# Unread products in TensorE's waits of a fused four-layer perceiver kernel

## The chip, the cores and the metric

One core of a Trainium2 chip runs the whole program. The metric is device time in microseconds for one execution. Three runs of the kernel before were timed; their median is the time before.

## The reference

Sixteen sequences of 64 latents with 128 features (`x`, 16 x 64 x 128) pass through four layers; each layer adds a cross attention to a context of 1601 rows (16 x 1601 x 128), a self attention or recurrence, and a feed-forward part, each on a layer norm of the state:

```
x = x + L0_xattn(norm(x), ctx)            # differential attention, 16 heads
x = x + L0_attn(norm(x))                  # 16 heads of 8, rotated
x = x + L0_ffn(norm(x))                   # 4 experts, 2 chosen, silu
x = x + L1_xattn(ctx, norm(x), mask)      # 8 heads of 64, normed keys
x = x + L1_attn(norm(x))                  # diagonal recurrence
x = x + L1_ffn(norm(x))                   # 8 experts, relu
x = x + L2_xattn(norm(x), ctx)            # one head
x = x + L2_attn(norm(x))                  # causal, rotated
x = x + L2_ffn(norm(x))                   # 8 experts, gelu
x = x + L3_xattn(norm(x), ctx, mask)      # 16 heads of 64
x = x + L3_attn(norm(x))                  # causal, 32 largest scores
x = x + L3_ffn(norm(x))                   # quantised weight and low-rank part
```

## The kernel before, in words

The kernel packs two sequences into one tile of 128 rows, a "pair", and handles two pairs (four sequences) at a time. The loop in `program` runs four times; one iteration takes the stages one after another. Each stage is a block: every engine has its own list of instructions, engines wait for one another by semaphores, and all engines meet at the end of the block.

The stages of one iteration, with the function and the name used in this document:

- c0: `cross0`, once for each pair; long
- a0: `self_attention` (not causal), for both pairs; short
- m0: `experts`, 4 experts; PE works through expert products (L1331 up, L1352 down)
- c1: `cross1`, both pairs, long; it ends in a block of its own, from L2063, that projects and norms its result
- rc: `recurrence`, both pairs; short
- m1: `experts`, 8 experts
- x2: `cross2`, which is `fold_queries` (L2189) and then `attend` with two units
- a2: `self_attention`, causal
- m2: `experts`, 8 experts
- c3: `cross3`, once for each pair: `fold_queries` and then `attend` with 16 units
- a3: `self_attention_top`, causal, which picks scores with DVE's MAX8 and MATCH_REPLACE8 (L1234, L1241)
- qf: `quantised`, then the store of the result and a restart of the semaphores

Nearly every stage begins with `LayerNorm`: DVE takes statistics (L195, L199, L201), POOL a power (L211), DVE forms the normed rows (L204), PE turns them (L218, `on_tensor`), ACT moves the result out of PSUM (L225), and only then can PE do the first products of the stage. PE has nothing to do until L204. In `attend`, PE makes the scores of unit 0 (L272), and must then wait until DVE has read them (L343 or L347) before it writes the scores of unit 1. In `self_attention`, between the scores (L889) and the turning of the exponentials (L898), PE waits for DVE (L977, L978) and ACT (L923). The weighing is L906, with 32 small products. In `recurrence`, the two projections (L2119, L2120) are followed by DVE's and ACT's scan until L2123.

`M.psA` to `M.psD` are four PSUM banks, `M.psS` four more. `M.w("ident")` is the 128 x 128 identity in float32. A float32 product of this kernel is two PE instructions (with a weight load each); a transpose is one.

Of the kernel before, what the change touches and what calls it, by code (L numbers as in the profile page):

```python
# [178 lines left out]
ONLY0 = 4 * (4 * 3 * P)  # L179


class LayerNorm:


# [26 lines left out]
        pool.tensor_tensor(M.stat[:, 9 * n:10 * n], M.stat[:, 8 * n:9 * n], M.w("neg_half")[:, 0:n],  # L211
                           ALU.pow).then_inc(self.rstd.sem, 1)

    def on_tensor(self, pe):
        M = self.M
        for i, k in enumerate(self.ks):
            pe.wait_ge(self.normed.sem, self.normed.at(i + 1))
            mm = pe.transpose(M.psA[:, i * P:(i + 1) * P], M.XN(k), M.w("ident"))  # L218
        mm.then_inc(self.turned.sem, 1)
        pe.wait_ge(self.moved.sem, self.moved.at(1))  # L220
# [16 lines left out]
def attend(nc, M, *, units, parts, keys, values, bufs, pt, consume, bias=None, keep=None, scale=1.0, first=None, load=None):  # L237
# [18 lines left out]
    with nc.Block(no_gpsimd_drain=True) as block:  # L256
# [5 lines left out]
        @block.tensor  # L262
        def _(pe):
            def score(u):
                if first is not None:
                    first(pe, u, "cols")
                if u >= 1:
                    pe.wait_ge(used.sem, used.at(u))
                for r, queries, b in parts(u):
                    for a in range(0, S, 512):  # L270
                        m = min(512, S - a)
                        mm = pe.matmul(M.psS[r, a:a + m], queries, keys(b, a, m), start=True, stop=True)  # L272
                mm.then_inc(scores.sem, 1)

            def turn(u):
                pe.wait_ge(weights.sem, weights.at(u + 1))
                for c, js in enumerate(chunks):
                    g = u * NC + c
                    if g >= 3:
                        pe.wait_ge(moved.sem, moved.at(g - 2))  # L280
                    for i, j in enumerate(js):
                        a, m = tiles[j]
                        mm = pe.transpose(banks[g % 3][0:m, i * P:(i + 1) * P], buf(u)[:, a:a + m], M.w("ident"))  # L283
                    mm.then_inc(turned.sem, 1)

            def weigh(u):
                if first is not None:
                    first(pe, u, "rows")
                if u >= 1:
                    pe.wait_ge(consumed.sem, consumed.at(u))  # L290
                of = parts(u)
                for n, (r, _, b) in enumerate(of):
                    for c, js in enumerate(chunks):
                        if n == 0:
                            pe.wait_ge(moved.sem, moved.at(u * NC + c + 1))
                        for j in js:
                            m = tiles[j][1]
                            mm = pe.matmul(M.psD[:, r], values(b, j), pt[0:m, j * P + r.start:j * P + r.stop],  # L298
                                           start=(j == 0), stop=(j == len(tiles) - 1))
                mm.then_inc(weighed.sem, 1)  # L300

            for u in range(units + 2):
                if u < units:
                    score(u)
                if u >= 2:
                    weigh(u - 2)
                if 1 <= u <= units:
                    turn(u - 1)
# [103 lines left out]
def cross0(nc, M, k, places, load_cols):  # L412
# [74 lines left out]
    with nc.Block(no_gpsimd_drain=True) as block:  # L487
# [22 lines left out]
        def _(pe):  # L510
# [75 lines left out]
                return pe.matmul(dst, L[b], M.w("same_token"), start=True, stop=True)  # L586

            project_keys(0)
            norm.on_tensor(pe)
            pe.matmul(M.psD[:, 0:P], M.w("x0_wq"), M.XNT(k), start=True, stop=True).then_inc(q_done.sem, 1)  # L590
            project_keys(1)
            pe.wait_ge(placed.sem, placed.at(16))
# [233 lines left out]
def self_attention(nc, M, n, *, rope, biased, causal, scale, load=None):  # L826
# [29 lines left out]
    with nc.Block(no_gpsimd_drain=True) as block:  # L856
# [6 lines left out]
        def _(pe):  # L863
            if causal:
                for g in range(4):
                    pe.matmul(ps[:, 8 * g:8 * (g + 1), :], M.w("ident"),
                              M.w("causal").unsqueeze(1).broadcast_to((P, 8, T)), start=True, stop=False,
                              skip_group_check=True)
            norm.on_tensor(pe)
            names = ["wq", "wk", "wq_turned", "wk_turned"]  # L870
            for i, name in enumerate(names):
                bank = [M.psA, M.psC][i // 2]
# [10 lines left out]
            for k in BOTH:  # L883
                for i in range(4):
                    for b in range(2):
                        t = k * P + b * T
                        for g in range(4):
                            d = slice(32 * g, 32 * (g + 1))
                            mm = pe.matmul(ps5[b * T:(b + 1) * T, g, k, i, :], qb[d, i, t:t + T], k_[d, t:t + T],  # L889
                                           start=not causal, stop=True, skip_group_check=True)  # L890
            mm.then_inc(scored.sem, 1)
            for f in range(2):
                pe.wait_ge(expd.sem, expd.at(f + 1))
                if f == 0:
# [125 lines left out]
def self_attention_top(nc, M, n, *, scale, top, load):  # L1020
# [38 lines left out]
    with nc.Block(no_gpsimd_drain=True) as block:  # L1059
# [5 lines left out]
        def _(pe):  # L1065
            for b, hh, r in quarters:
                for g in range(2):
# [2 lines left out]
                    pe.matmul(psL[r, g], M.w("ident")[:, 0:HALF],  # L1070
                              M.w("causal")[:, 0:HALF].unsqueeze(1).broadcast_to((P, 8, HALF)),
                              start=True, stop=False, skip_group_check=True)
            norm.on_tensor(pe)
            for i, name in enumerate(("wq", "wk")):
                mm = pe.matmul(M.psA[:, 2 * P * i:2 * P * (i + 1)], M.w(pre + name), M.xnT[:, :], start=True, stop=True)
            mm.then_inc(proj.sem, 1)
# [31 lines left out]
            for k in BOTH:  # L1108
                for c in range(2):
                    mm = pe.matmul(outL[k][:, c], ptL[:, (2 * k + c) * P:(2 * k + c + 1) * P], vL[k][:, c], start=True,  # L1110
                                   stop=True)
            mm.then_inc(weighed.sem, 1)
            for k in BOTH:
                for g in range(2):
                    pe.wait_ge(chosen.sem, chosen.at(2 * k + g + 1))
# [401 lines left out]
def cross1(nc, M, batch_seen, weights, load_rows):  # L1517
# [540 lines left out]
    with nc.Block(no_gpsimd_drain=True) as block:  # L2058
        @block.tensor
        def _(pe):  # L2060
            for k in BOTH:
                for h in range(8):
                    mm = pe.matmul(M.psA[:, k * P:(k + 1) * P], UT[k][:, h, :], M.w("x1_vo")[:, P * h:P * (h + 1)],  # L2063
                                   start=(h == 0), stop=(h == 7))
            mm.then_inc(done.sem, 1)

        @block.vector
        def _(dve):
# [30 lines left out]
def recurrence(nc, M, load):  # L2099
# [7 lines left out]
    with nc.Block(no_gpsimd_drain=True) as block:  # L2107
# [9 lines left out]
        def _(pe):  # L2117
            norm.on_tensor(pe)
            pe.matmul(M.psA[:, 0:N], M.w("rc_wd"), M.xnT[:, :], start=True, stop=True)  # L2119
            pe.matmul(M.psA[:, N:2 * N], M.w("rc_wi"), M.xnT[:, :], start=True, stop=True).then_inc(proj.sem, 1)  # L2120
            for k in BOTH:
                pe.wait_ge(scanned.sem, scanned.at(2 * (k + 1)))
                mm = pe.transpose(M.psB[:, k * P:(k + 1) * P], out[:, k * P:(k + 1) * P], M.w("ident"))  # L2123
# [339 lines left out]
def store_pairs(nc, M, i, out):  # L2463
    stored, loaded = M.count("pair_stored"), M.count("pair_loaded")
    with nc.Block(no_gpsimd_drain=True) as block:
        @block.sync
        def _(sp):
            for k in BOTH:
                sp.dma_start(out[bass.ds(2 * i + k, 1)].rearrange("o t d -> (o t) d"), M.X(k)).then_inc(stored.sem, 16)
            sp.wait_ge(stored.sem, stored.at(32))  # L2470
            sp.wait_ge(loaded.sem, loaded.at(16 * PAIR_LOADS))
    stored.passed(32)
    loaded.passed(16 * PAIR_LOADS)

# [186 lines left out]
```

## Time and profile before

| | us |
|---|---|
| median of 3 runs | 4481.7 (4477.15 to 4491.81) |
| the profiled execution | 4482.94 |
| its span, first to last instruction | 4481.1 |
| PE busy | 3508.7 |
| DVE busy | 2752.9 |
| ACT busy | 2155.2 |
| POOL busy | 1095.5 |

The span is what lies between the first and the last instruction of the core; the profiled execution's own time is 1.8 us more. The profile also has, for every stretch, the TensorE clock that was granted, as a share of full speed: 1.00 is 2.4 GHz and 0.50 is 1.2 GHz. The second iteration, whose rows are shown below, runs from about 1180 to 2282 us.

### The profile page before, as it was taken

What the parts mean: (1) busy time and instruction counts of PE and PEld (TensorE: products, weight loads), DVE (VectorE), ACT (ScalarE), POOL (GpSimd) and SP (SyncE); (2) the same over time, 40 slices, a digit from 0 to 9 for tenths busy, and PEclk for the clock granted to TensorE, in tenths of its full rate; (3) what the DMA queues carried; (4) which work ended last, traced back from release to release, by engine and by line L of the source; (5) the groups of instructions that cost most, each with busy time, mean ns of one, the idle gap of its engine ahead of it and who ended that gap; (6) DMA issues with size and microseconds to landing.
All of it is one profiled execution on the core that took longest, in us unless ns stands there. A gap on an engine that the chain in (4) does not pass through costs nothing. (4 is left out here: it accounts for less than half of the span.)

```text
span 4481.1 us, 67732 instructions
## 1 busy us (share of the span) xinstructions
PE 3508.7 (78%) x24980; PEld 2513.5 (56%) x25068; DVE 2752.9 (61%) x6745; ACT 2155.2 (48%) x4166; POOL 1095.5 (24%) x693
## 2 busy tenths in 40 slices
PE   4776897899477698799857769889976767987996
PEld 3444565777345355577634536667754453566774
DVE  2886653466787664356678666436667866633665
ACT  2773652333476464244357546324436745632432
POOL 1553530000244453000035355100004525510000
PEclk9998998899798899899979889989988988998997
DMA  6550011011244002000144200300015510020001
GB/s 206 71 90 10 19 47 68 4 34 31 37 69 77 11 19 98 15 12 26 32 63 62 59 19 12 112 1 19 19 32 74 70 41 17 19 105 5 16 19 32
DMA packets 108118, 198.67 MB, mean 44 GB/s; under 512 B 9442, under 2 KB 84108, under 8 KB 105868
## 3 DMA queue, kind: packets, MB, share of 16 engines
q1 hardware_dynamic: 107788, 194.25, 19.5%
q8 instruction: 210, 3.44, 0.3%
q14 instruction: 120, 0.98, 0.1%
HBM read 141.23 MB, written 0.52 MB: 32 GB/s over the span
## 5 line engine op out<-in xcount | busy, mean ns | idle before, releaser
L211 POOL TENSOR_TENSOR stat<-stat,weights 128x2 f32<-128x2 f32 (+1 forms) x56 | 36.8, 656 | 2290.4 <-DVE stat L201 2168.9
L701 POOL TENSOR_TENSOR arena<-arena 128x1601 f32<-128x1601 f32 x120 | 431.8, 3599 | 318.1 <-DVE arena L746 318.1
L733 DVE TENSOR_SCALAR_CACHE_REDUCE arena<-scores_banks 128x1024 f32<-128x1024 f32 (+1 forms) x512 | 486.4, 987 | 36.6 <-PE scores_banks L544 35.9
L644 ACT ACTIVATE arena<-arena,small 128x1601 f32<-128x1601 f32 x256 | 418.8, 1636 | 131.8 <-DVE small L736 128.4
L1813 POOL TENSOR_TENSOR row_numbers<-row_numbers,weights 128x8 f32<-128x8 f32 (+1 forms) x224 | 377.7, 1687 | 416.2 <-DVE row_numbers L1860 413.6
L272 PE MATMUL scores_banks<-ctx_cols,arena 128*128 128x512 f32 (+3 forms) x1088 | 412.3, 528 | 37.7 <-PEq L2169 21.8
L298 PE MATMUL bank_d<-arena,ctx_rows 128*128 128x128 f32 (+3 forms) x3536 | 423.0, 277 | 4.3 <-DVE arena L2259 4.3
L298 PEld LDWEIGHTS bank_d<-arena,ctx_rows 128*128 128x128 f32 (+1 forms) x3536 | 405.3, 192 | 5.8 <-DVE arena L2259 5.8
L272 PEld LDWEIGHTS scores_banks<-ctx_cols,arena 128*128 128x128 f32 (+1 forms) x1088 | 197.5, 193 | 252.0 <-issue 233.5
L544 PE MATMUL scores_banks<-arena,weights 128*128 128x512 bf16 (+1 forms) x936 | 241.7, 343 | 123.2 <-DVE arena L733 80.0
L1859 DVE TENSOR_REDUCE row_numbers<-weights 128x8 f32<-128x512 f32 (+1 forms) x224 | 153.1, 683 | 213.5 <-ACT weights L1738 160.9
L314 ACT ACTIVATE arena<-arena,small 128x1601 f32<-128x1601 f32 x136 | 222.5, 1636 | 107.0 <-DVE small L349 106.4
L343 DVE TENSOR_TENSOR arena<-scores_banks,arena 128x1601 f32<-128x1601 f32 x128 | 232.9, 1819 | 49.5 <-PE scores_banks L272 49.5
L345 DVE CUSTOM_DVE_ANT_0 arena<-arena 128x1601 f32<-128x1601 f32 x128 | 234.1, 1829 | 4.4
L1668 PE MATMUL bank_d<-arena,weights 128*128 128x128 f32 (+2 forms) x1792 | 225.5, 280 | 13.9 <-DVE small L1910 6.7
L1668 PEld LDWEIGHTS bank_d<-arena,weights 128*128 128x128 f32 (+2 forms) x1792 | 209.6, 191 | 37.7 <-DVE small L1910 21.4
L544 PEld LDWEIGHTS scores_banks<-arena,weights 128*128 128x128 bf16 x1024 | 67.8, 99 | 274.3 <-DVE arena L733 193.7
L225 ACT ACTIVATE x_normed_T<-bank_a 128x256 f32<-128x256 f32 (+1 forms) x52 | 18.2, 351 | 393.2 <-PE bank_a L218 393.2
L324 ACT ACTIVATE arena<-bank_a 128x512 f32<-128x512 f32 (+1 forms) x188 | 95.7, 509 | 164.8 <-PE bank_a L283 164.8
L353 DVE RECIPROCAL small<-small 128x1 f32<-128x1 f32 x136 | 22.3, 164 | 248.2 <-ACT arena L314 248.2
L324 ACT ACTIVATE arena<-bank_b 128x512 f32<-128x512 f32 (+1 forms) x180 | 93.4, 519 | 157.9 <-PE bank_b L283 157.9
L324 ACT ACTIVATE arena<-bank_c 128x512 f32<-128x512 f32 (+1 forms) x176 | 92.5, 525 | 146.3 <-PE bank_c L283 146.3
(438 smaller groups left out, 7859.4 us busy)
## 6 DMA issues: line engine op xcount, KB each, us to landing
arena<-weights SPq DMA_DIRECT2D x256, 150.1 KB, 4.5
weights<-in_weights SPq DMA_DIRECT2D x8, 4096.0 KB, 12.7
ctx_cols<-in_ctxT SPq DMA_DIRECT2D x34, 800.5 KB, 7.3
ctx_rows<-in_ctx SPq DMA_DIRECT2D x34, 768.0 KB
arena<-weights SPq DMA_DIRECT2D x128, 100.1 KB, 4.6
arena<-in_experts SPq DMA_DIRECT2D x4, 3072.0 KB, 10.1
weights<-in_weights SPq DMA_DIRECT2D x1, 11791.0 KB, 43.2
arena<-in_ctxT SPq DMA_DIRECT2D x8, 800.5 KB
```

Source lines behind the costliest of these rows:

```text
L272: mm = pe.matmul(M.psS[r, a:a + m], queries, keys(b, a, m), start=True, stop=True)
L298: mm = pe.matmul(M.psD[:, r], values(b, j), pt[0:m, j * P + r.start:j * P + r.stop], start=(j == 0), stop=(j == len(tiles) - 1))
L314: act.activation(buf(u), buf(u), ACT.Exp, bias=col(0, u), scale=scale, accum_out=col(1, u)).then_inc(probs.sem, 1)
L324: act.activation(pt[0:m, js[0] * P:(js[-1] + 1) * P], banks[g % 3][0:m, 0:len(js) * P], ACT.Copy).then_inc(moved.sem, 1)
L343: dve.tensor_tensor(buf(u), ps, keep(u), ALU.mult).then_inc(used.sem, 1)
L345: link(dve.tensor_tensor_reduce(buf(u), buf(u), bias(u), 1.0, -3e38, ALU.add, ALU.max, col(2, u)))
L544: mm = pe.matmul(M.psS[:, a:e], unit_queries(u)[:, P * s:P * (s + 1)], stack(u)[:, a:e], start=True, stop=True)
L644: act.activation(buf(u, s), buf(u, s), ACT.Exp, bias=negmax_col(u, s), accum_out=first_total(u) if s == 0 else second_total(u)).then_inc(p ...
L701: pool.tensor_tensor(buf(u, 0), buf(u, 0), buf(u, 1), ALU.add).then_inc(weights.sem, 1)
L733: dve.tensor_scalar(buf(u, s)[:, a:e], M.psS[:, a:e], 1.0, None, ALU.mult, ALU.max, accum_out=max_col(u, s, p)).then_inc(used.sem, 1)
L1668: mm = pe.matmul(M.psD[:, 0:P], rows[0:m, b % 3, j, :], pt[0:m, j * P:(j + 1) * P], start=(j == 0), stop=(j == NK - 1))
L1813: pool.tensor_tensor(stat_cols(n, 1)[0:m], stat_cols(n, 0)[0:m], half[0:m, 0:8], ALU.pow).then_inc(rn.sem, 1)
```

## The change

A helper issues n products of the identity with the identity into a bank that nobody reads before it is written anew. It waits for nothing and signals nothing. It is called, each iteration:

- 6 products ahead of the turning of the norm, in a0, m0, rc, m1, x2, m2, both c3 and qf (not in c0, a2 and a3, where PE has work ahead of the norm);
- 7 after the scores of unit 0 in `attend` (x2 and both c3), and 7 after the scores in a0 and a2;
- 14 in a3 after the first weighing (L1110), 8 after c1's last projection (L2063), 9 after rc's projections, 10 in the block that stores.

```diff
+def keep_busy(pe, M, bank, n):
+
+    for _ in range(n):
+        pe.matmul(bank[:, 0:P], M.w("ident"), M.w("ident"), start=True, stop=True)
...
@@ LayerNorm
-    def on_tensor(self, pe):
+    def on_tensor(self, pe, busy=6):
         M = self.M
+        keep_busy(pe, M, M.psA, busy)
...
@@ attend
                 if u < units:
                     score(u)
+                if u == 0:
+                    keep_busy(pe, M, M.psD, 7)
...
@@ cross0, and the same in self_attention_top
-            norm.on_tensor(pe)
+            norm.on_tensor(pe, busy=0)
...
@@ self_attention
-            norm.on_tensor(pe)
+            norm.on_tensor(pe, busy=0 if causal else 6)
...
             mm.then_inc(scored.sem, 1)
+            keep_busy(pe, M, M.psD, 7)
...
@@ self_attention_top
             mm.then_inc(weighed.sem, 1)
+            keep_busy(pe, M, M.psA, 14)
...
@@ cross1, last block
             mm.then_inc(done.sem, 1)
+            keep_busy(pe, M, M.psC, 8)
...
@@ recurrence
             pe.matmul(M.psA[:, N:2 * N], M.w("rc_wi"), M.xnT[:, :], start=True, stop=True).then_inc(proj.sem, 1)
+            keep_busy(pe, M, M.psC, 9)
...
@@ store_pairs
             sp.wait_ge(loaded.sem, loaded.at(16 * PAIR_LOADS))
+
+        @block.tensor
+        def _(pe):
+            keep_busy(pe, M, M.psD, 10)
```

## Rows read from the trace of the kernel before

**Rows 1.** The page: busy time by engine, and the granted clock in 40 slices

```profile
PE 3508.7 (78%) x24980; PEld 2513.5 (56%) x25068; DVE 2752.9 (61%) x6745; ACT 2155.2 (48%) x4166; POOL 1095.5 (24%) x693
...
PEclk9998998899798899899979889989988988998997
```

**Rows 2.** The cores: span, mean granted clock

```profile
core 0: 4481.1 us, clock 0.906
```

**Rows 3.** Stretches: length, busy PE, PEld, DVE, ACT, POOL, then clock, DMA, GB/s

```profile
1441.50:1465.38 23.88, 18.27 (x69) 15.77 (x70) 9.55 (x35) 6.27 (x14) 0.70 (x1) 0.50 0.00 1
...
1782.82:1803.30 20.48, 8.95 (x23) 6.13 (x24) 10.46 (x44) 2.70 (x9) 1.39 (x2) 0.50 0.72 238
...
1834.02:1840.86 6.84, 4.95 (x8) 1.85 (x9) 0.60 (x2) 0.77 (x2) 0.06 (x1) 0.50 0.00 0
...
1868.16:1871.56 3.40, 3.40 (x5) 1.37 (x5) 1.40 (x7) 0.00 (x0) 0.70 (x1) 0.50 0.04 7
...
1881.82:1888.64 6.82, 3.18 (x14) 2.79 (x15) 5.63 (x6) 3.15 (x5) 0.00 (x0) 0.50 0.00 0
...
1892.06:1909.12 17.06, 11.57 (x35) 8.73 (x35) 5.79 (x31) 4.59 (x12) 0.69 (x1) 0.50 0.00 0
...
1939.84:1943.24 3.40, 3.40 (x18) 3.40 (x18) 2.66 (x3) 0.00 (x0) 0.00 (x0) 0.50 0.21 63
...
2226.56:2288.00 61.44, 20.26 (x73) 13.22 (x74) 37.22 (x243) 13.57 (x50) 1.25 (x2) 0.50 0.03 7
```

**Rows 4.** Timeline of m0's norm: start, duration, engine, [idle before]

```profile
1457.22 0.49 DVE L195 BATCH_NORM_STATS2 stat<-x_state 128x6 f32<-128x128 f32 x2 [0.38 <-PEq L856]
...
1459.01 0.60 DVE L204 TENSOR_SCALAR x_normed<-x_state,stat 128x128 f32<-128x128 f32 x2 [0.81 <-POOL stat L211]
...
1459.41 0.73 PE L218 MATMUL bank_a<-weights,x_normed 128*128 128x128 f32 x2 [3.02 <-DVE x_normed L204]
```

**Rows 5.** Timeline, PE: float32 instructions of 128 columns at full clock

```profile
1195.90 1.06 PE L531 MATMUL bank_b<-weights,ctx_cols 128*128 128x128 f32 x8
```

**Rows 6.** Timeline, PE: projections in a0 and a2, weighing in a0 twice

```profile
1429.37 2.07 PE L873 MATMUL bank_a<-x_normed_T,weights 128*128 128x256 f32 x4 [0.47 <-ACT x_normed_T L225]
...
1873.54 1.13 PE L873 MATMUL bank_a<-x_normed_T,weights 128*128 128x256 f32 x4 [0.47 <-ACT x_normed_T L225]
...
346.06 3.98 PE L906 MATMUL bank_d<-arena 128*128 128x32 f32 x32
...
1445.93 6.87 PE L906 MATMUL bank_d<-arena 128*128 128x32 f32 x32
```

**Rows 7.** Timeline, PE: where dense work begins in m0, m1, x2, m2

```profile
1461.48 9.07 PE L1331 MATMUL scores_banks<-x_normed_T,arena 128*128 128x256 f32 x32
...
1799.60 5.53 PE L1331 MATMUL scores_banks<-x_normed_T,weights 128*128 128x256 f32 x16
...
1837.87 6.13 PE L272 MATMUL scores_banks<-ctx_cols,arena 128*64 128x512 f32 x16 [0.93 <-PEq L2169]
...
1903.43 6.50 PE L1331 MATMUL scores_banks<-x_normed_T,weights 128*128 128x256 f32 x16
```

**Rows 8.** Timeline, PE: a0's turning, rc's turning, a2's mask products

```profile
1441.78 1.11 PE L898 MATMUL bank_a<-weights,arena 128*128 128x128 f32 x4 [3.66 <-ACT arena L923]
...
1793.66 0.84 PE L2123 MATMUL bank_b<-weights,arena 128*128 128x128 f32 x2 [3.73 <-DVE arena L2144]
...
1867.48 5.37 PE L866 MATMUL scores_banks<-weights 128*128 128x512 f32 x8 [0.83 <-PEq L393]
```

**Rows 9.** Timeline, PE: c3's norm, second scores and first turning

```profile
1938.91 0.33 PE L218 MATMUL bank_a<-weights,x_normed 128*128 128x128 f32 x1 [2.60 <-DVE x_normed L204]
...
1952.24 4.61 PE L272 MATMUL scores_banks<-ctx_cols,arena 128*128 128x512 f32 x8 [1.92 <-DVE arena L343]
...
1957.34 0.66 PE L283 MATMUL bank_a<-weights,arena 128*128 128x128 f32 x4 [0.49 <-DVE arena L354]
```

**Rows 10.** Timeline, PE: a3 after the first weighing

```profile
2246.22 1.12 PE L1117 MATMUL scores_banks<-weights,arena 128*128 128x128 f32 x4 [5.42 <-DVE arena L1250]
```

More of the change, by code:

```diff
@@ L1072, in _ @@
                               start=True, stop=False, skip_group_check=True)
-            norm.on_tensor(pe)
+            norm.on_tensor(pe, busy=0)
             for i, name in enumerate(("wq", "wk")):
```

## The prediction

> **What bounds the kernel.** I read the page first: PE is busy 78% of the span, DVE 61%, and the granted clock is below full in many slices [rows 1]. The line of the core gives a mean clock of 0.906 [rows 2]. The clock has two levels, 1.2 and 2.4 GHz, so 2 x (1 - 0.906) = 19% of 4481 us, some 840 us, ran at the lower one. The question is which of that time PE spends working while the others wait. So next I asked for stretches with edges where the clock turned [rows 3]. The reader is to see that the low stretches are the short stages, where PE is busy 44% (1782.82 to 1803.30: 8.95 of 20.48 us) or 33% (the last row). In these stages one engine works at a time: DVE, POOL, DVE, PE, ACT, PE in a norm, so what PE does there is on the path, and twice as slow.
>
> Then I read timelines around each call of the helper. The wait ahead of a turning in m0 [rows 4]: the stage begins at 1457.22, the turning at 1459.41, 2.19 us later. The same chain stands ahead of the other norms for both pairs. PE had been idle 3.02 us, so 0.83 of it lies before the stage begins; c3's norm, for one pair, shows 2.60 [rows 9], by the same count 1.8 from the stage's start.
>
> **What a product costs.** Eight instructions of 128 columns took 1.06 us at full clock [rows 5], 0.13 each. At the low clock the weighing's instructions took 6.87 / 32 = 0.215 each [rows 6]. A product has two: 0.25 us or 0.43 us. Six are 1.6 or 2.6 us against a wait of 2.19, so 0.4 us late at the low clock, 0.6 with a first weight load, and hidden at the high one. Seven in a0 and a2 (1.8 or 3.0) fit the wait of 3.66 [rows 8]; seven in c3 fit 1.92 [rows 9] only at the high clock, and hardly; nine in rc (2.3 or 3.9) against 3.73 [rows 8]. That is 130 products an iteration, 32 to 56 us of PE's time, nearly all in idle time.
>
> **Do such products raise the clock?** Rows 3 show it rising at 1871.56 after 3.40 us in which PE ran nothing but L866 [rows 8], whose weights are the same identity. Busy PE alone isn't enough: it stayed low from 1441.50 to 1461 with the 6.87 us of L906 at full occupancy, but only 32 columns each [rows 3, 6]. The added ones have 128 columns.
>
> A rule speaks against part of it. The row first: from 1881.82 to 1888.64 PE ran the last scores and then only transposes (L898), busy 3.18 us, and the clock rose at 1888.64 [rows 3]. The Trainium skill, "TensorE: Matmul & The Clock Gate", Part 4, says that a transpose does not count as busy PE in the same way. The trace disagrees as far as it goes. Its case is a rival below.
>
> The same page, Part 1, puts what warming up costs at under 1% of a typical kernel's span, an estimate of at most 45 us here. My ceiling below is twice that; the measured durations decide, and the sum by that rule would be 4438 us or more.
>
> **The sum, an iteration.** First the ceiling, if the clock were high all through, then what I take.
>
> - a0, projections: L873's first group took 2.07 us low and 1.13 in a2 high [rows 6]; two such groups 1.8, the turning 0.3: 2.1. Long work of c0 ends just ahead, so one wait alone has to be bridged. I take 1.4.
> - a0, from the scores on: L906 took 6.87 in this iteration, 3.98 in the first [rows 6]. By the trace two of four iterations had it slow: (2.9 + 0) / 2 = 1.5, and with L898's second half (8 instructions by 0.215 - 0.13, 0.7; the first half is followed by a wait for ACT) and the output product (0.7), 3.0. L906's narrow products are likely to drop the clock again after it. I take 1.5.
> - m0: dense work starts at 1461.48 [rows 7] and the clock rose at 1465.38: half of 3.9 is 1.95, with turning (0.3) and router (0.3) 2.5. I take half, 1.2, as sparse work lies ahead.
> - rc: ceiling 1.0 (L2119 and L2120, four instructions like L873's four: 2.07 - 1.13) + 0.5 for two turnings = 1.5; I take 1.0.
> - m1: dense from 1799.60, high at 1803.30: 1.85, with turning and router 2.5. I take 1.9, since rc's nine and the norm's six stand right ahead.
> - x2: from 1837.87 to 1840.86 low, 1.5; L2189 (two such instructions) and turning 0.85: 2.35. I take 1.8.
> - a2: L898 and output 1.5. I take 0.6.
> - m2: dense from 1903.43, high at 1909.12: 2.85, its router part 0.9, less what ACT's start of the gelu then limits: 3.2. I take half, 1.6.
> - c3: 3.40 us low right at the folding, in this pair and as long in the next [rows 3]: 1.7 each, 3.4. The wait ahead is 2.60 [rows 9]. I take 2.5.
> - qf: 1.3 of ceiling; products that start low there are as likely to come late. I take 0.3.
> - c3's seven: the second scores took 4.61 us, of which at most half can go, but the turning at 1957.34 waits for DVE's L354, not for them [rows 9]: 0. If that cover were gone, 2.3 each.
> - a3's fourteen: done (3.5 to 6.0 us) before the next turning at 2246.22, which waited 5.42 [rows 10]; DVE's rounds go on long after, the clock will be low again for the last turning, and DVE sets the pace with its 37.2 of 61.4 us [rows 3]: 0, or 0.6 late at the worst.
> - The store's ten: hidden behind the store and the restart; PE idles until the next c0: 0. At the low clock 4.3 us, which could stick out by 0.4.
>
> Ceiling 23.3; taken 13.8. Against it stand norms where the products start low: three of 0.6, 1.8. That leaves 12.0 an iteration, 48 us over four.
>
> The profiled execution took 4482.9 us, the median of runs is 4481.7; 4482.9 - 48 = 4435, and I say **4434** against the median.
>
> What is late next: in m0, m1 and m2 PE stays the bound (32 instructions in m0 stand 9.07 us without a wait [rows 7]), so what is saved ahead is kept. In c3 ACT's move after L2189 comes sooner by the same 1.7. DMA moves nearly nothing in most of these stretches [rows 3].
>
> **Rivals.**
>
> - *All is won.* The clock stays high from c1's end to c3. For: the gaps left are then under 1 us. Against: L906 and the output chains. 23.3 x 4 = 93, 4390 us; up to 4405 counts here. Chance 0.10.
> - *Little is won* (no change): each stage lies on the wrong side of the turning points, and the clock rises when it did before. For: L898's and L906's stretch was 77% busy and stayed low [rows 3]; six products make a wait of 2.19 us only just full. Net under 3.4 us an iteration: 4468 to 4495. Chance 0.12.
> - *Late turnings* (slower). The clock is low where the products start and they never raise it. Place: L218. Price: 0.6 in each of the seven norms for both pairs, 1.0 in each of c3's two (2.8 against 1.8), 1.3 in x2 (seven, 3.2 against a wait like the 1.92 of rows 9), 0.4 in rc, 0.4 in the store: 8.3 us an iteration, +33, 4516 us. It decides where the stages' gain falls under 5 us an iteration against these 8.3, for then the time is above 4495. Chance 0.05.
> - *Transposes count for nothing.* Then a0's and a2's turnings cannot hold the clock: 1.5 + 0.6 lost, and m0's 1.2: 3.3 x 4 = 13, 4448 us. Chance 0.05. (This is the rule of the skill's Part 4 named above.)
> - *The forecast*, part of the stages won: 4405 to 4468. Chance 0.68.
>
> **The numbers.** A difference of 0.3% (13 us) is what a measurement of this kernel can tell. Faster by more, below 4468: 0.10 + 0.68 + 0.05 = 0.83. Within: 0.12. Slower, above 4495: 0.05. The range takes in the forecast, the transposes' case, half of the case where all is won and the edge of no change: 4397 to 4474.
>
> **What would show it.** The mean clock goes up from 0.906 to about 0.93 or 0.94, with PE's busy time at the same time changed little: products added (32 to 56 us x 4), real work shortened. L906 takes about 4 us in all four a0. In m1 and x2 the low stretch ahead of the dense part is gone. L218 starts at 2.19 us after the stage's start, or at 2.8 where the clock is low. Between 2226 and 2288 little changes but for a short high stretch after the fourteen. It is wrong if low stretches only move, for instance into the experts' first products, or if products run at 0.43 us in most norms; and if L218 comes late in most stages, it is the slower case.

## The result, and the profile after

The changed kernel takes 4464.1 us (median of 13 runs, 4458.5 to 4474.9) against 4484.2 us of the kernel before on the same chip: ratio 0.9959, 95% interval 0.9949 to 0.9969. It is faster by 0.4%, some 20 us, where 48 were forecast. The time lies in the range; the size of the gain was wrong. A ratio in this document isn't the quotient of the two medians beside it; the two can differ by up to 0.1% (here the quotient would be 0.9955).

The profiled execution is the fastest of the 13. First its page, busy time and granted clock, as [rows 1]:

```profile
PE 3609.7 (81%) x26020; PEld 2635.3 (59%) x26108; DVE 2753.0 (62%) x6745; ACT 2154.8 (48%) x4166; POOL 1095.4 (25%) x693
...
PEclk9998999999799899899989889989988988998998
```

Then its core, as [rows 2]:

```profile
core 0: 4456.4 us, clock 0.928
```

PE has 1040 instructions more, which are the products, and is busy 101 us longer; the other engines did the same work. The clock rose to 0.928: 2 x (1 - 0.928) x 4456 = 642 us at the low level instead of 842. So the mechanism is there: 200 us less at the low clock. But the gain in time was a tenth of that. The low stretches of the same iteration as in [rows 3] (columns as there):

```profile
1440.90:1451.12 10.22, 8.44 (x30) 7.22 (x30) 3.70 (x23) 2.73 (x7) 0.70 (x1) 0.50 0.00 0
1778.86:1789.05 10.19, 8.84 (x29) 7.34 (x29) 4.21 (x26) 2.48 (x9) 0.69 (x1) 0.50 0.44 129
1823.19:1826.60 3.41, 3.41 (x8) 1.03 (x8) 0.00 (x0) 0.00 (x0) 0.00 (x0) 0.50 0.00 0
1864.17:1867.58 3.41, 3.41 (x46) 3.29 (x37) 3.05 (x4) 0.24 (x1) 0.00 (x0) 0.50 0.02 5
1870.99:1888.06 17.07, 14.36 (x62) 12.97 (x62) 5.67 (x17) 2.73 (x6) 0.69 (x1) 0.50 0.00 0
1922.19:1925.59 3.40, 3.03 (x15) 2.69 (x15) 1.43 (x3) 0.28 (x1) 0.40 (x1) 0.50 0.42 121
```

Compare the length of each with busy PE. Before, the low stretches were full of waits (8.95 us busy of 20.48, 44%). Now they are shorter but full (8.84 of 10.19, 14.36 of 17.07), some of it products. Much of the low time that went lay in waits, where it had cost nothing.

Stage by stage, each measured from the POOL operation of its norm to the next such operation, the mean of four iterations in us (in the last iteration, qf is taken to the end of the span). The gains add up to 6.1 us an iteration, 24 in all, which is what lies between the two profiled executions. The last column is explained with the pairs below.

| stage | before | after | gain | forecast term | mean gain of five pairs |
|---|---|---|---|---|---|
| c0, both | 245.1 | 245.9 | -0.8 | 0 | -0.4 |
| a0 | 29.70 | 27.14 | 2.6 | 2.9 | 3.0 |
| m0 | 28.47 | 28.58 | -0.1 | 1.2 | 0.2 |
| c1 | 298.86 | 298.54 | 0.3 | 0 | -0.3 |
| rc | 10.87 | 9.73 | 1.1 | 1.0 | 0.2 |
| m1 | 37.00 | 37.75 | -0.8 | 1.9 | 1.4 |
| x2 | 35.14 | 34.68 | 0.5 | 1.8 | 1.6 |
| a2 | 29.87 | 31.39 | -1.5 | 0.6 | 1.7 |
| m2 | 39.52 | 37.19 | 2.3 | 1.6 | 0.5 |
| c3, both | 272.9 | 270.7 | 2.2 | 2.5 | -0.3 |
| a3 | 58.14 | 56.18 | 2.0 | 0 | 0.4 |
| qf and store | 14.07 | 15.91 | -1.8 | 0.3 | 0.3 (no store's ten) |

Now the rows behind some of these lines. TensorE's timeline of the norms ahead of m0 and rc and of the dense work, as [rows 4], [rows 6] and [rows 7] (L185 are the products, L225 the turning, L916 the weighing, L1342 the experts' first products, L279 the scores of x2):

```profile
1435.51 3.66 PE L916 MATMUL bank_d<-arena 128*128 128x32 f32 x32
...
1443.44 2.90 PE L185 MATMUL bank_a<-weights 128*128 128x128 f32 x12 [0.83 <-PEq L865]
1446.13 0.64 PE L225 MATMUL bank_a<-weights,x_normed 128*128 128x128 f32 x2
...
1448.11 8.67 PE L1342 MATMUL scores_banks<-x_normed_T,arena 128*128 128x256 f32 x32
...
1770.24 1.58 PE L185 MATMUL bank_a<-weights 128*128 128x128 f32 x12 [2.77 <-PEq L2069]
1772.43 0.58 PE L225 MATMUL bank_a<-weights,x_normed 128*128 128x128 f32 x2 [0.61 <-DVE x_normed L210]
...
1784.67 5.86 PE L1342 MATMUL scores_banks<-x_normed_T,weights 128*128 128x256 f32 x16
...
1822.61 6.32 PE L279 MATMUL scores_banks<-ctx_cols,arena 128*64 128x512 f32 x16 [0.92 <-PEq L2182]
...
1872.52 6.88 PE L916 MATMUL bank_d<-arena 128*128 128x32 f32 x32
```

For a2 the kernel before showed this, in the same iteration (L889 are the scores, L898 the turning of the exponentials, L906 the weighing):

```profile
1879.70 1.59 PE L889 MATMUL scores_banks<-arena 32*64 32x64 f32 x128 [3.14 <-DVE arena L955]
1885.03 1.12 PE L898 MATMUL bank_a<-weights,arena 128*128 128x128 f32 x4 [3.74 <-ACT arena L923]
...
1888.92 4.02 PE L906 MATMUL bank_d<-arena 128*128 128x32 f32 x32
```

The weighing in a0 is now fast (3.66 us, 6.87 before); the one in a2, fast before (4.02), is slow (6.88): the slow part moved. At the high clock the six products end 0.61 us before the turning is ready, which starts 2.19 us after the stage, as before. At the low clock they run 2.90 us and the turning starts 2.69 after: 0.5 late. In m0 this eats what L1342 gains (9.07 to 8.67).

The end of the iteration, all engines, first before, then after:

```profile
2275.31 0.91 SPq L2469 DMA_DIRECT2D out<-x_state  x2
2282.05 0.29 DVE L2460 COPY x_state<-arena 128x256 f32<-128x256 f32 x1 [7.22 <-issue]
```

```profile
2255.28 4.60 PE L185 MATMUL bank_d<-weights 128*128 128x128 f32 x20 [0.70 <-PEq L2303]
2255.39 0.91 SPq L2482 DMA_DIRECT2D out<-x_state  x2
2264.91 0.29 DVE L2473 COPY x_state<-arena 128x256 f32<-128x256 f32 x1 [10.01 <-issue]
```

From the store's issue to the copy of the next pair it is 6.74 us before, 9.52 now. The ten products seem to stand on the path into the restart; the first experiment tests it.

And a3, TensorE's timeline of the small score products, before, then after:

```profile
2221.25 1.36 PE L1097 MATMUL scores_banks<-arena 32*32 32x64 f32 x115
2224.41 1.35 PE L1097 MATMUL scores_banks<-arena 32*32 32x64 f32 x128 [1.81 <-issue]
2228.16 0.35 PE L1097 MATMUL scores_banks<-arena 32*32 32x32 f32 x13 [2.40 <-issue]
```

```profile
2203.16 1.84 PE L1107 MATMUL scores_banks<-arena 32*32 32x64 f32 x171
2207.30 0.92 PE L1107 MATMUL scores_banks<-arena 32*32 32x32 f32 x85 [2.29 <-issue]
```

Two waits that no semaphore explains ("issue") stand inside this stream before, one now: 17.3 us of them in the whole kernel before, 10.7 after. Nothing in the change touches these products. About 8 of the 20 us (4 x 2.0) come from there. The experiments have to say why. (They are 128 products an iteration, which are 256 instructions and as many weight loads; where an expectation below says 512 small products, it means these 512 instructions.)

### The profile page after: what moved, and what is told of

The parts are those of the page before. It is cut to its first block and busy times, and to the rows that moved or that the text cites. A ratio compares the mean times of both kernels' runs of the same rounds, so it can differ in the third digit from the quotient of the medians.

```text
span 4456.4 us, 69812 instructions
## 1 busy us (share of the span) xinstructions
PE 3609.7 (81%) x26020; PEld 2635.3 (59%) x26108; DVE 2753.0 (62%) x6745; ACT 2154.8 (48%) x4166; POOL 1095.4 (25%) x693
## 5 line engine op out<-in xcount | busy, mean ns | idle before, releaser
L279 PE MATMUL scores_banks<-ctx_cols,arena 128*128 128x512 f32 (+3 forms) x1088 | 399.9, 517 | 24.8 <-PEq L2182 21.9
L279 PEld LDWEIGHTS scores_banks<-ctx_cols,arena 128*128 128x128 f32 (+1 forms) x1088 | 192.7, 189 | 230.8 <-issue 224.8
```

## The experiments

Ratios are to the kernel before, from runs on the same chip, with their 95% interval.

**1. The parts.** Without the store's ten (the changed kernel less this block):

```
-        @block.tensor
-        def _(pe):
-            keep_busy(pe, M, M.psD, 10)
```

> The changed kernel without the ten products in the storing block. Theory A (they stick out behind the store: 4.60 us at the low clock, and the next iteration's first copy comes 9.5 us after the store's issue instead of 6.7): the stretch from qf's norm to the next c0's norm goes back from 15 to 18 us to some 15.2 in all iterations, and the kernel gains 7 to 9 us on the changed one, about 4456 us. Rival B (the ten are hidden, the longer stretch comes from something else, such as the restart or instruction fetch): no change, 4464.

4459.0 us, ratio 0.9934 (0.9918 to 0.9949). The last stage is back at 13.99 us, 1.9 less an iteration, so the ten do stick out. What they cost the kernel is 8 us by that stage, 5 by the medians and 11 by the ratios.

Only the six ahead of norms, all other `keep_busy` lines taken out:

> Only the six products ahead of the norms are left. Theory A (each stage gains or loses by where the clock's turns fall, so both kinds of products matter together): rc keeps half of its gain, m2 and c3 keep theirs where the clock stays high over the norm alone, a0 loses its 2.6 us; about 4470. Rival B (the products ahead of norms are what costs, by 0.5 us of lateness each at the low clock): slower than the kernel before, 4490 to 4500.

4472.7 us, 0.9968 (0.9955 to 0.9981), as theory A had it. The stages came out otherwise in part: rc kept nothing (10.9 us) and c3 lost 2.2 us, m2 kept 1.5.

Only those between (`busy=0` at every norm, no store's ten):

> No products ahead of norms and none at the store; those behind scores, in rc, behind cross1's projection and in a3 are left. Theory A: a0 keeps most of its 2.6 us an iteration, rc and m2 lose theirs; 4468 to 4476. Rival B (the norms' six are what costs): better than the changed kernel, about 4445 to 4455, since nothing comes late any more.

4495.2 us, 1.0018 (1.0006 to 1.0029), slower than either theory had it. So the norms' products aren't what costs; without them the others win nothing. Each half alone, 0.3% and -0.2%, doesn't add up to both together, 0.7%. A bridged wait being worth something only where the next is bridged too would explain it; but each half was tried at one place only, and the experiments below show that the place alone moves such figures, so this isn't shown. In both runs a3 is short (55.4 us), with its fourteen products and without them.

The same number of products, but with 8 columns moved:

```
-        pe.matmul(bank[:, 0:P], M.w("ident"), M.w("ident"), start=True, stop=True)
+        pe.matmul(bank[:, 0:8], M.w("ident"), M.w("ident")[:, 0:8], start=True, stop=True)
```

> The same number of products at the same places, but with 8 columns moved instead of 128, so that each takes nearly the same time at the low clock and gives PE hardly any work. It separates lateness from the clock. If the gain comes from the granted clock alone, it vanishes: mean clock 0.906 or less, a0 near 30 us and m2 near 39.5 in spite of the same number of instructions, and the time is that of the kernel before plus the lateness, 4484 to 4505. If mere occupancy of PE were what the clock follows, the clock and the stages would look as in the changed kernel, about 4464.

4512.7 us, 1.0059 (1.0041 to 1.0078). Its core, then its six products ahead of m0's norm and the turning behind them (TensorE's timeline):

```profile
core 0: 4508.1 us, clock 0.899
```

```profile
1465.05 2.70 PE L185 MATMUL bank_a<-weights 128*128 128x8 f32 x12 [0.83 <-PEq L865]
1467.60 0.67 PE L225 MATMUL bank_a<-weights,x_normed 128*128 128x128 f32 x2
```

Narrow products take nearly as long (2.70 against 2.90 us), but the clock is 0.899. The instructions are as many and stand where they stood, and a3 has its one wait as in the changed kernel (56.2 us), so neither the number of instructions nor their place accounts for the 49 us between the two kernels. What the products win, they win through the clock. Most of the 28 us above the kernel before lie in two stages: a2 (33.1 us, 29.9 before) and the last one with the store's ten (16.5, 14.1 before), 22 in all.

**2. The place of the code.** The kernel before with nothing added to the loop, only unread products in the setup, while TensorE waits for the first load. They put the loop's instructions further on in memory (100 products are 200 instructions and 200 weight loads):

```
+            pe.wait_ge(zeroed.sem, zeroed.at(1))
+            for _ in range(100):
+                pe.matmul(M.psD[:, 0:P], M.xn[:, 0:P], M.xn[:, 0:P], start=True, stop=True)
             pe.wait_ge(loaded.sem, loaded.at(32))
```

> The kernel before, with one addition: 100 products of a cleared tile, which nothing reads, ahead of the load that the setup waits for (TensorE is idle there until 44.48 us), so that in the loop no instruction is added and the loop's instructions of TensorE only lie further on in the instruction memory, about as far as in the changed kernel. Theory (the attention a3 became shorter through the place of its code, not through the clock: its 512 small products carry two waits of about 2 us that no semaphore explains, in the changed kernels one): a3 falls from 58.1 us to 55.5 to 56.5, with one such wait per iteration, the other stages stay, and the kernel takes about 4475 us, ratio 0.998. Rival (a3 gained from the clock or from the start at another time): a3 stays at 58.1 +- 0.3, two waits, ratio 1.000.

4494.5 us, 1.0015 (1.0003 to 1.0028). a3 fell to 55.9 us. TensorE's timeline of it:

```profile
2229.88 1.84 PE L1097 MATMUL scores_banks<-arena 32*32 32x64 f32 x171
2234.30 0.99 PE L1097 MATMUL scores_banks<-arena 32*32 32x32 f32 x85 [2.58 <-issue]
```

One wait, as in the changed kernel, from a shift alone: the theory holds for a3. But the kernel wasn't faster. In the profiled execution (4502.3 us, 8 above the median) c0's first stage rose by 2.2 us, a2 by 2.2, c1 by 1.1, m1 by 0.9, and the clock fell to 0.892 (0.887 to 0.899 over the twelve runs). So a second thing seems to hang on small shifts: where the low stretches fall. No theory had it, and the next runs are about it.

The same shift in the changed kernel without the store's ten:

> The changed kernel without the store's ten, with 100 unread products in the setup's wait, which shift the loop's code alone. Theory (the work is worth more than the luck of its placing): it stays faster than the kernel before and than before with the same shift (4494.5), by 15 us or more: 4455 to 4475 us. Rival (the gain of this version was the luck of its code's place and phase): 4480 us or more, within 10 us of before shifted alike.

4466.3 us, 0.9957 (0.9943 to 0.9972). Here the shift brings the second wait back, and a3 to 57.6 us:

```profile
2215.88 1.18 PE L1107 MATMUL scores_banks<-arena 32*32 32x64 f32 x99
2218.72 1.35 PE L1107 MATMUL scores_banks<-arena 32*32 32x64 f32 x128 [1.66 <-issue]
2222.19 0.46 PE L1107 MATMUL scores_banks<-arena 32*32 32x32 f32 x29 [2.12 <-issue]
```

The traces say more of these waits. The profile lists a DMA queue of kind "instruction" (q8), which moves a packet of 16 KB some 210 times in the kernel before. In a3 of the kernel before, its packets start in the windows 2221.8 to 2221.9 and 2225.5 to 2225.6 us (queue: packets, MB, share):

```profile
q8 instruction: 1, 0.02, 74.2%
q8 instruction: 1, 0.02, 74.2%
```

The two waits end at 2224.41 and 2228.16 us, 2.6 us after each. It is so everywhere: the twenty profiled executions of this document have 100 such waits, all in a3, and each ends 2.2 to 2.9 us after the start of a packet of this queue. Between two waits of one a3 stand 128 matmul instructions, in the kernel before and here.

**3. The same code, a little later.** Four chained copies on VectorE, which only delay the end of each iteration (by 1.8 us in the trace, 7 in all); first in the changed kernel without the store's ten, then in the kernel before:

```
+            for _ in range(4):
+                link(dve.tensor_copy(M.at(512, 512), M.at(0, 512)))
```

> The changed kernel without the store's ten, with four chained copies on VectorE (about 2 us) added at the end of each iteration, where they can only delay. Theory (the clock turns on a beat of its own, and the same code's stage times depend on where the beat finds them): the sum of the stages from the recurrence to c3 is not the same in the four iterations and not that of the run without the delay, by several us each way (that run showed 421 and 428 us in turn), while the delayed stage is longer by about 2 us; total between 4455 and 4475 us. Rival (the stage times follow from the code alone): 421 and 428 in turn as before, and 4 x 2 us = 8 us more, 4467 us.

4470.5 us, 0.9965 (0.9952 to 0.9977). From rc to c3 its iterations took 421.8, 428.0, 421.8 and 421.8 us; without the delay 421.5, 428.0, 421.5 and 428.2. The code is the same in each. Here are the four in the delayed kernel (stretches, columns as in [rows 3]):

```profile
681.57:1103.41 421.84, 387.01 (x2583) 312.79 (x2582) 225.40 (x397) 156.36 (x296) 4.58 (x8) 0.95 0.06 19
1777.22:2205.18 427.96, 394.47 (x2582) 316.00 (x2582) 225.39 (x397) 156.71 (x296) 4.58 (x8) 0.93 0.06 19
2879.74:3301.58 421.84, 387.02 (x2583) 312.77 (x2582) 225.39 (x397) 156.35 (x296) 4.58 (x7) 0.95 0.06 19
3975.45:4397.27 421.82, 387.03 (x2583) 312.81 (x2582) 225.40 (x397) 156.36 (x296) 4.58 (x7) 0.95 0.06 19
```

In the slower one PE's clock is 0.93 and not 0.95, and PE is busy 7.5 us longer with the same instructions; the other engines are busy as long as in the rest, and the DMA share is the same. So the 6.1 us (6.5 without the delay) are the clock's.

> The kernel before with the same four chained copies at the end of each iteration (about 2 us that only delay). Theory (where the low stretches of the clock fall follows from small shifts in time, whatever the work: moving the loop's code alone cost before 10 us net of a gain of 9 in a3): the stages' sums change by several us though no work in them does; after taking off 8 us for the copies the kernel lies anywhere in 4470 to 4500 us. Rival (before is stable, its four iterations showed the same 425.3 us from the recurrence to c3): 425.3 again in all four, and 4484 + 8 = 4492 us.

4515.8 us, 1.0074 (1.0054 to 1.0095): 34 us above the kernel before on this chip (4481.7) for a delay of 7, more than the theory had. From rc to c3 429.1, 429.1, 431.3 and 431.3 us where the kernel before had 425.3 four times. Its a2 takes 34.2 us instead of 29.9, as TensorE's timeline shows:

```profile
1889.39 1.11 PE L898 MATMUL bank_a<-weights,arena 128*128 128x128 f32 x4 [3.74 <-ACT arena L923]
...
1893.54 6.87 PE L906 MATMUL bank_d<-arena 128*128 128x32 f32 x32
```

Both are at the low clock; in the kernel before a2's weighing took 4.02 us.

**4. Pairs.** Two more shifts for both kernels, so that the change can be read at five places:

> The kernel before with 24 unread products in the setup's wait. Theory (the kernel before stands at a lucky place, its two shifted forms took 4494 and 4516 us): 4487 to 4510 us. Rival (those two were the exceptions): 4475 to 4487. A third of the theory: where a3 shows one unexplained wait it takes 55 to 56.5 us, where two, 57.5 to 58.3.

> The kernel before with 60 unread products in the setup's wait. As with 24: theory 4487 to 4510 us, rival 4475 to 4487.

> The changed kernel without the store's ten, with 24 unread products in the setup's wait. Theory (over the places of the code the products are worth about 30 us; three pairs so far gave 25, 45 and 28): 20 to 45 us below the kernel before shifted alike, 4455 to 4475. Rival (at most places they are worth under 15 us).

> The same with 60 unread products in the setup's wait: 20 to 45 us below the kernel before shifted alike, 4455 to 4475 us; rival under 15 us.

| place | before | changed, no store's ten | difference | a3, before / changed |
|---|---|---|---|---|
| as it is | 1 | 0.9934 | 0.66% | 58.1 / 56.3 |
| shift 24 | 1.0001 (0.9992 to 1.0011) | 0.9960 (0.9945 to 0.9974) | 0.41% | 56.1 / 58.2 |
| shift 60 | 1.0007 (0.9995 to 1.0018) | 0.9943 (0.9925 to 0.9962) | 0.64% | 58.3 / 56.0 |
| shift 100 | 1.0015 | 0.9957 | 0.58% | 55.9 / 57.6 |
| delayed | 1.0074 | 0.9965 | 1.09% | 58.1 / 56.4 |

The medians of the four runs, in the order of the expectations: 4491.1, 4494.5, 4473.8 and 4465.2 us, beside 4490.3 of the kernel before. The mean of the differences is 0.68%, 30 us. At 24 it is 17 us by the medians, less than the 20 to 45 expected. (The stage gains of the five pairs, in the table far above, are from one profiled execution each; at 24 these lie 43 us apart, so that pair counts for too much there.) The theory of a lucky place of the kernel before was half right: no other of its five is faster, but a shift alone costs only 0 to 0.15%, and at 24 nothing that can be told. At 24 and 100 a3 saves 2 us an iteration, 8 in all, and the kernel isn't faster, so something else took at least as much; the clock in these runs was 0.887 to 0.899, against 0.896 to 0.906 in the runs of the kernel before beside them. The last column holds over both kernels: one wait of the kind above, 55.9 to 56.4 us; two, 57.6 to 58.3 (shift 24 before has one, changed two).

**5. Four products in place of six.** `busy=4` ahead of norms, no store's ten, at three places:

> The changed kernel without the store's ten, and with four products instead of six ahead of each norm's turning. At the low clock six take 2.90 us and the turning starts 0.5 us late; four would take about 1.95 us, inside the wait of 2.2. Theory (what the norms' products cost is their lateness at the low clock, in m1, m2 and where a norm starts low): 0.5 us for each late turning comes back, two to four of them per iteration, 1 to 2 us per iteration, and the kernel takes 4451 to 4455 us, ratio 0.992. Rival (six are needed to keep the clock up through the norm's wait): more low time, 4465 us or more.

> Four products ahead of norms in place of six, no store's ten, and the four copies that delay each iteration by about 2 us. Theory (four do not hold the clock where six do): 4480 us or more, about 15 us above the same delay with six (4470.5). Rival (the 28 us that four cost were a matter of phase): 4465 to 4475 us.

> Four products ahead of norms in place of six, no store's ten, and the 100 products in the setup. Same two theories as the run with the delay: six hold the clock where four don't (15 us or more above the same shift with six), or the difference between four and six changes its sign with the code's place.

4487.2 us (1.0004, 0.9993 to 1.0015), 4486.7 (1.0011, 1.0000 to 1.0023) and 4473.4 (0.9975, 0.9960 to 0.9990), against 0.9934, 0.9965 and 0.9957 with six: slower by 0.70, 0.46 and 0.18%, of which the last can't be told from noise (7 us by the medians, where the expectation had 15). The lateness did vanish, as the theory had it. TensorE's timeline of the first of the three:

```profile
1454.92 2.05 PE L185 MATMUL bank_a<-weights 128*128 128x128 f32 x8 [0.83 <-PEq L865]
1457.11 0.73 PE L225 MATMUL bank_a<-weights,x_normed 128*128 128x128 f32 x2
...
1459.19 9.18 PE L1342 MATMUL scores_banks<-x_normed_T,arena 128*128 128x256 f32 x32
```

The turning starts 2.19 us after the products again, not 2.69, but L1342 takes 9.18 us instead of 8.67. The rival holds: six late ones do better than four punctual ones at two places, and no worse at the third.

**6. More waits filled.** Four ahead of norms, and twelve before a0's and a2's scores, fourteen in rc:

```
+            keep_busy(pe, M, M.psD, 12)
             pe.wait_ge(queries.sem, queries.at(1))
...
-            keep_busy(pe, M, M.psC, 9)
+            keep_busy(pe, M, M.psC, 14)
```

> As the run with four products ahead of each norm's turning, and two waits more filled: twelve products ahead of the wait for the queries in the latents' self-attention (TensorE idle 3.13 us there, after which the clock fell at 1864.5 us) and fourteen in place of nine in the recurrence (1.72 us idle were left, after which it fell at 1778.9). Theory (what is left of the forecast gain is missing since these waits still drop the clock, and m1, a2 and m2 then run their dense parts low): m1 falls by 1 to 2 us, a2 from 31.4 to about 29, m2 by up to 1, together 2 to 5 us per iteration, 4435 to 4448 us, ratio 0.989 to 0.991. Rival (the clock's turns follow their own beat, and what one stage gains another gives back): the sum from the recurrence to c3 stays within 1 us of the run with four products.

4491.5 us, 1.0011 (1.0002 to 1.0019). The theory failed: m1 took 37.0 us, a2 32.1, m2 39.4, and a0 even 32.4. From rc to c3 its iterations take 427.9 us in the mean, the run with four products 427.8: the rival's case.

**7. c3.** In its second stage, at shift 60, TensorE's timeline shows why its forecast gain is missing:

```profile
2064.11 1.58 PE L185 MATMUL bank_a<-weights 128*128 128x128 f32 x12 [0.70 <-PEq L402]
2065.88 0.33 PE L225 MATMUL bank_a<-weights,x_normed 128*128 128x128 f32 x1 [0.19 <-DVE x_normed L210]
2066.57 3.84 PE L2202 MATMUL scores_banks<-x_normed_T,weights 128*128 128x128 f32 x32 [0.37 <-ACT x_normed_T L232]
2072.68 4.68 PE L279 MATMUL scores_banks<-ctx_cols,arena 128*128 128x512 f32 x8 [2.27 <-PEq L2182]
```

The folding runs high (3.84 us, 5.47 in the kernel before), the next wait is 2.27 us, and the scores behind it run low: 4.68 us instead of 2.98 in the kernel before. Eight products in that wait:

```
             mm.then_inc(done.sem, 1)
+            keep_busy(pe, M, M.psD, 8 if len(ks) == 1 else 0)
```

> The changed kernel without the store's ten and shifted by 60, as before, with eight products more where the cross-attention c3 waits for ScalarE to move the folded queries (2.27 us idle at 2072.68, after which the clock was low for the first scores, which took 4.68 us instead of 2.98). Theory (c3's forecast gain of 2.5 us is missing since the norm's six only move the low stretch of 3.4 us from the folding to the scores, and the next wait has to be bridged too): both c3 stages start their scores high, 136.96 and 136.21 us become 135.3 and 134.5, and the kernel gains 3 to 3.5 us per iteration, to 4451 to 4454 us. Rival (VectorE and ScalarE set c3's pace): no change, 4465 us.

> The same eight products without the shift, a candidate for the fastest version. Theory: c3a and c3b at 134.5 to 136 us each, 4448 to 4456 us; rival: as the same kernel without them, 4459, or with the low stretches somewhere else, above it.

4458.1 us (0.9942, 0.9928 to 0.9957) and 4463.1 (0.9943, 0.9926 to 0.9961), against 0.9943 and 0.9934 without them: no gain that can be told, where 11 to 14 us were expected at shift 60. c3's second stage did fall, from 136.2 to 134.8 and 135.4 to 134.9 us, but the first rose (137.0 to 137.3, 136.6 to 137.9). At shift 60, in its third iteration, TensorE's timeline:

```profile
3026.34 2.98 PE L279 MATMUL scores_banks<-ctx_cols,arena 128*128 128x512 f32 x8 [0.48 <-PEq L2182]
...
3031.24 3.01 PE L279 MATMUL scores_banks<-ctx_cols,arena 128*128 128x512 f32 x8 [0.30 <-DVE arena L352]
...
3038.19 4.24 PE L279 MATMUL scores_banks<-ctx_cols,arena 128*128 128x512 f32 x8
```

Both first scores are high now, and the third is low (4.24): behind the next wait, 2.09 us for VectorE at 3036.34. Filling one wait hands the low stretch to the next.

## Why the prediction was wrong

**What bounds the kernel, and the mechanism: right.** PE's low clock in the short stages costs time, and products raise it, 0.906 to 0.928 (forecast 0.93 or 0.94). The run with 8 columns shows that what the products win comes through the clock.

**The price of a product: right**, 1.58 and 2.90 us for six, against 1.6 and 2.6 with 0.2 for a first load; the turning is 0.5 late at the low clock. Four norms an iteration start low (m0, m1, m2, qf), 2.0 us against the 1.8 taken.

**Some single terms: right as to what a stage can give.** a0 gave 2.6 for 2.9, rc 1.1 for 1.0, and at shift 60 m1 takes 35.1 and x2 33.0 us, 1.9 and 2.1 below the kernel before, for forecast 1.9 and 1.8. None held at every place: rc gave 0.15 at four of the five, and a2 anything from -1.2 to 4.1. m0's 1.2 came at none of the five (0.7 at most).

**The transposes.** A rule stood against a0's and a2's terms; by it 4448 us would have come. The Trainium skill, "TensorE: Matmul & The Clock Gate", Part 4, says that a transpose does not count as busy PE in the same way. The trace of the kernel before disagrees, and more clearly than the prediction read it: the scores ahead had ended at 1881.29 us (1879.70 + 1.59), so the 3.18 us that PE was busy from 1881.82 to 1888.64, where the clock rose, are the transposes of L898 alone. What a0 and a2 gained doesn't speak to it, since the seven products added there aren't transposes; no run added transposes alone.

**The failed step: the sum.** It took each term from the low stretch that the kernel before has in that stage, multiplied by a share, and added them, as if the others stayed where they are. They don't, which the prediction had named as its own sign of being wrong. In the changed kernel m1 lost 0.8 us in place of 1.9 gained, since the low stretch from 1778.86 reaches to 1789.05, 4.4 us into the dense part from 1784.67 (3.7 before). a2 lost 1.5 in place of 0.6 gained, since its weighing now falls into the stretch from 1870.99. x2 kept 0.5 of 1.8: 1823.19 to 1826.60 lies on its scores, which take 6.32 us (6.13 before). m0 gave -0.1 for 1.2. These four are 7.4 us an iteration, 30 in all. The reverse case, a part that ran high before and could only lose, wasn't priced: a2's weighing, c0 and c3's scores are such places. Over five places the products gave 0.68%, 30 us, where 48 were taken: c3 (-0.3 for 2.5), m0, rc and m2 are what is missing on the average, m1, x2, a0 and a2 came.

**The store's ten: wrong.** Costed at nothing, "could stick out by 0.4"; they cost 1.8 us an iteration in the profile and 5 to 11 us in the runs. Without them 26 us (medians) to 30 (ratio) stand against the 48.

**a3's zero: wrong, for a reason outside the clock.** The fourteen products gave nothing, as forecast (a3 takes 55.4 us with one wait in both halves of the first experiment). But 2.0 us an iteration came from one wait less in the small products, and the shifts show that the place of the code decides it. That is luck. Take it away and the changed kernel's gain is some 12 us, 4472 us, inside the rival "little is won". That rival's reason, "each stage lies on the wrong side of the turning points", is the part of the truth that the forecast gave 12%.

**The numbers.** 4434 forecast, 4464 measured: inside 4397 to 4474, nearer its upper end. Measured were 0.4% as changed, 0.7% over the pairs and 1.1% at most, against a ceiling of 93 us, 2.1%. Four of the five pairs lie under 1% and one, 1.09%, above it. The Trainium skill, "TensorE: Matmul & The Clock Gate", Part 1, puts what warming up costs at under 1% of a typical kernel's span. For what could be won here that was the better guide than the ceiling; what a clock high throughout would give no run shows.

**Open.** That the waits in a3's stream end 2.2 to 2.9 us after a packet of the instruction queue, each of the 100, and that the place of the code sets their number, is shown. That TensorE stands there because its next instructions haven't come is the reading that fits both; no run set it apart. Where the low stretches fall after a change can't be forecast from these runs either. Which of the added groups earn their keep can't be told one by one, as single placings differ by more than they do.

The best version is the changed kernel without the store's ten: 0.9934 to 0.9965 of the kernel before (unshifted) at five places, and the two with the folding's eight are level with it.

## What to carry to other kernels

Here, filling waits held the clock with products of 128 columns and not with 8, and a filled wait often handed the low stretch to the next unfilled one. So price such a change by what every later stage can lose as well as by what the filled one gains, and don't add up the separate terms: they came to 48 us here, and 17 to 48 were there, 30 in the mean. Much of the low time lay in waits, so the mean clock didn't say what could be won: 200 us less of it gave 20 us. A difference under 0.5% in a kernel bound this way should be measured at several placings of its code, by a shift in the setup or a small delay, for both kernels alike, before it is put down to the edit.

## What the runs showed of the hardware

- A stage of unchanged code took few distinct times, repeated to 0.1 us: a2 29.9, 31.5, 33.7 or 34.6 us over the kernel before and its shifted forms. A delay of 1.8 us an iteration cost 34 us in place of 7.
- Unread float32 products of 128 columns held the clock, those of 8 columns held TensorE 93% as long (2.70 of 2.90 us) and left the clock at 0.899.
- A stream of 128 small float32 products (256 instructions and 256 weight loads) has one or two waits of 1.5 to 3.5 us without a semaphore. Each of 100 such waits ended 2.2 to 2.9 us after the start of a 16 KB packet of the DMA queue "instruction". In the kernel before, 24, 60 and 100 products in the setup, ahead of the loop, turned two such waits into one, left two, and turned two into one.
- The clock rose at 1888.64 us in the kernel before, after a stretch in which TensorE ran transposes alone (3.18 us busy of 6.82).
